# Who loads the ring of the scatter by source, and when the late scatters may start

**Profiler page.** One profiled execution on the slowest core, in us unless ns is written; L12 is line 12 of the kernel. 1 busy time (PEld: TensorE's weight loads), 2 busy tenths in 40 slices (PEclk: granted clock), 3 DMA queues, 4 the chain that ended last, 5 costly groups with the idle time before them and its releaser, 6 DMA issues.

```text
span 6478.4 us, 85825 instructions
## 1 busy us (share of the span) xinstructions
PE 4830.0 (75%) x23849; PEld 3402.0 (53%) x23850; DVE 4652.4 (72%) x5954; ACT 2238.5 (35%) x4540; POOL 2954.1 (46%) x3070
## 2 busy tenths in 40 slices
PE   8826999975888933477774777777778999965558
PEld 4415888864766733233332666666666555851213
DVE  9796776435877879899997888888885000259897
ACT  5623443433554333355552222222205000133334
POOL 0077777777777167786000777777740000000000
PEclk9999999997999955699996888888888999958777
DMA  9993444437899299854233666666641444036674
GB/s 238 266 241 91 140 139 137 140 117 235 287 297 310 97 319 331 272 163 131 70 75 103 217 214 216 218 214 220 219 103 48 151 155 151 30 92 199 184 208 134
DMA packets 719180, 1161.35 MB, mean 179 GB/s; under 512 B 270553, under 2 KB 486082, under 8 KB 704933
## 3 DMA queue, kind: packets, MB, share of 16 engines
q1 hardware_dynamic: 357339, 558.87, 30.6%
q0 software_dynamic: 128608, 306.51, 15.0%
q10 hardware_dynamic: 232938, 292.36, 13.1%
HBM read 672.47 MB, written 484.93 MB: 179 GB/s over the span
## 4 chain that ended last, share of the span: by engine, by line
DVE 31%; PE 29%; POOL 17%; issue 12%; DMA 7%; ACTq 2%; ACT 2%; SPq 1%; DVEq 0%; POOLq 0%
POOL slots_by_block_pair L939 13%; PE psall L1679 8%; PE psall L1531 8%; DVE arena L2233 7%; DVE arena L2242 6%; DVE arena L2207 6%; DMA arena<-table_x,arena 4%; POOL arena L981 3%; PE psall L1612 3%; DVE arena L2296 3%; DVE arena L2439 3%; DMA arena<-counts 1%; ACTq L1127 1%; POOL idle L941 1%; PE psall L1395 1%
## 5 line engine op out<-in xcount | busy, mean ns | idle before, releaser
L981 POOL DMA_INDIRECT arena<-table_x,arena x856 | 958.1, 1119 | 800.5 <-DMA arena<-slots_by_src 524.7
L939 POOL DMA_INDIRECT slots_by_block_pair<-arena x806 | 830.8, 1031 | 580.0 <-DVE arena L1993 314.6
L1589 PE MATMUL psall<-arena 128*65 128x312 f32 (+3 forms) x3000 | 896.3, 435 | 255.9 <-DVE arena L2242 255.9
L970 POOL DMA_INDIRECT slots_by_src<-arena,pos_s x806 | 929.1, 1153 | 256.6 <-issue 225.3
L1612 PE MATMUL psall<-arena 128*125 128x256 f32 x1712 | 578.5, 511 | 350.1 <-DVE arena L2296 350.1
L1138 ACT ACTIVATE arena<-psall 128x250 f32<-128x250 f32 (+2 forms) x1002 | 327.4, 368 | 1459.7 <-PE psall L1624 1048.3
L1531 PE MATMUL psall<-arena 128*128 128x250 f32 x2880 | 655.3, 383 | 186.9 <-DVE arena L2187 87.3
L1589 PEld LDWEIGHTS psall<-arena 128*65 128x65 f32 (+1 forms) x3000 | 348.5, 129 | 803.0 <-DVE arena L2242 485.1
L1504 PE MATMUL psall<-shared_w,arena 128*128 128x256 f32 x3264 | 750.5, 383 | 1.5 <-DVE arena L2142 1.5
L1531 PEld LDWEIGHTS psall<-arena 128*128 128x128 f32 x2880 | 539.9, 192 | 302.7 <-issue 243.2
L1612 PEld LDWEIGHTS psall<-arena 128*125 128x125 f32 x1712 | 438.8, 263 | 466.7 <-DVE arena L2296 370.1
(11 more groups left out here) (327 smaller groups left out, 7231.8 us busy)
## 6 DMA issues: line engine op xcount, KB each, us to landing
arena<-counts SPq DMA_DIRECT2D x375, 312.5 KB, 3.4
arena<-slots_by_src SPq DMA_DIRECT2D x107, 1040.0 KB
filters<-arena ACTq DMA_DIRECT2D x204, 520.0 KB, 2.7
arena<-filters POOLq DMA_DIRECT2D x160, 520.0 KB
slots_by_src<-shared_on SPq DMA_DIRECT2D x8, 9230.0 KB, 80.9
weights_out<-arena ACTq DMA_DIRECT2D x125, 320.0 KB, 3.0
counts<-arena ACTq DMA_DIRECT2D x125, 312.5 KB
weights_in<-arena ACTq DMA_DIRECT2D x125, 312.5 KB
```

Source lines behind the costliest of these rows:

```text
L939: G.indirect_dma_start(slots_c, bass.IndirectOffsetOnAxis(ap=pos_c[:, j, q:q + 1], axis=0), rec_c[:, c, :], None).then_inc(s["scattered_c" ...
L970: G.indirect_dma_start(slots_s, bass.IndirectOffsetOnAxis(ap=pos_s[:, c:c + 1], axis=0), ring_s[:, g % SLOTS, c % TG, :], None).then_inc(r ...
L981: G.indirect_dma_start(hg[:, f % 2, j, :], None, t_x1, bass.IndirectOffsetOnAxis(ap=pay_s[:, f % 2, j, S_IDX:S_IDX + 1].bitcast(I32), axis ...
L1589: last = MM(ps[gat_bank(n, wn, h_, c)][0:F + 1, 0:z - a], rows, g["e1"][:, q % g["RE"], a:z], start=(b == 0), stop=(b == NT - 1))
```

**Old kernel.**

- time, median of 3 (lowest to highest): 6477.75 us (6466.53 to 6479.0)
- the profiled execution: time, span: 6480.12 us, 6478.4 us
- scatter by source (L970): first and last start: 1501.3 us, 3028.3 us
- first build: first matmul (L1531) to the start of the late scatters: 1520 us to 2277 us
- masks and maxima: about 2287 to 2690 us
- first attention: about 2700 to 3490 us
- share of the 16 DMA engines in 1500-1900, 1900-2100, 2140-2275 us: 0.89, 0.93, 0.14
- the same in 2275-2690, 2700-3000, 3050-3300 us: 1.00, 0.54, 0.23

**Task.**

```python
edge_index = jnp.stack([src, dst])
h = jnp.maximum(_layernorm(x, axis=-1), 0.0)
x = x + _L0_gnn_ref(h, edge_index, ...)          # attention: softmax over edges, segment_sum
h = jnp.maximum(_layernorm(x, axis=-1), 0.0)
x = x + _L1_gnn_ref(h, edge_attr_20, ...)
# in _L1_gnn_ref:
filt = jax.nn.silu(rbf @ Wf1 + bf1) @ Wf2 + bf2
msg = x[col] * filt
agg = jax.ops.segment_sum(msg, row, num_segments=x.shape[0])
```

**Patch.** Two edits. `S2_EARLY`, the number of groups whose loads GpSimd issues at the start, goes from 64 to 4, so SyncE loads groups 4 to 105. And GpSimd's wait for the end of the first build, ahead of group 106, is gone; GpSimd then loads groups 106 and 107 and goes on as before.

```diff
-S2_EARLY = 16 * SLOTS
+S2_EARLY = SLOTS
 assert S2_EARLY <= 4 * NT + 7 - SLOTS
 
 S2_LATE = S2_G - 24 * SLOTS
...
             for g in range(S2_G):
                 if g == S2_LATE:
-
-                    pool.wait_ge(s["cb_mm"], 1 + T1)
                     for k in (g, g + 1):
                         own_load(k)
```

**Predicted.** Bounds: VectorE, TensorE and evictions in the first build, then the masks, then VectorE in the first attention. Build about +17 us and attention -10 us gave +7 us, 6485 us, 8 times in 10 between 6463 and 6507.

**Outcome.** Run time stayed within half a per cent, up by 0.16%.

The kernel after takes 6489.47 us (median of 17 runs, 6484.11 to 6499.53), the kernel before 6479.2 us on the same chip (17 runs, 6466.53 to 6489.36). The ratio is 1.0016, 95% interval 1.0009 to 1.0024: slower by about 10 us. The medians lie 0.16% apart, inside the 0.2% that the prediction called no change; the interval reaches past that bound, to 0.24%. The profiled execution of after has a span of 6484.8 us, 6.4 us more than that of before.

What follows compares the result with a forecast made beforehand.

Steps and rivals of the forecast that it cites:

- The end of the scatter: Scatter beside build and masks: late groups start near 2080 us instead of 2277, scatter ends near 2690 instead of 3028.
- Cost of the other feeding: First build: about 60 steps go from 6.25 to 6.67 us, up to 25 us, of which half is counted.
- the slower case: Build pays the whole 0.42 us per step, wait at 2696 stays: +28 us, 6506 us; slower by over 0.2%: 0.35.
- Steps back at the first pace: First build: 8 steps return to the pace beside GpSimd's own loads, 6.25 us a step; -3 us.
- steps newly beside the scatter: First build: some 12 steps with evictions, before free of the scatter, get it at 0.65 us each; +8 us.
- The padded end: End of the first build, without evictions: should not care about the scatter beside it.
- The masks: Masks, 2287 to 2690 us: keep the scatter beside them as before.
- The attention: First attention: 2 us back from VectorE's work and 8 us from the transfer wait at 2696 us; -10 us.
- the middle of the attention: First attention, VectorE full with or without scatter: L2233 falls only from 859 to 852 ns, so 300 us give 2 us.
- The whole: Whole kernel: net +17 - 10 = +7 us, 6485 us, no change that counts; within 0.2%: 0.48.

Runs made afterwards that it cites:

- the first experiments: Wait removed alone, SyncE's feeding alone, whole change with GpSimd slowed, whole change with small SyncE loads; compared on one chip, kernel before 6479.97 us there (35 runs).

**Why the prediction was right, and where it was not.**

**The main cause of the 10 us.** SyncE's queue keeps the ring full, so GpSimd scatters groups 4 to 63 faster and more bytes move beside the first build (314 instead of 289 GB/s). Under that traffic ScalarE's loads of block ends into registers take 3.76 us instead of 3.24 us in the median, and the first 44 of them 155.4 us instead of 131.5 us together; they hold up the evictions, TensorE waits 15.3 us more for cleared banks, and the 61st of the build's 120 steps comes 15.8 us later. With the feeding changed alone it came 14.9 us later, with the wait removed alone 0.0 us. With loads of half as many values the lag was 5.7 us. By its end the build is 13.9 us longer, and the first attention gives 6.2 us back.

**The end of the scatter.** Forecast: late groups from about 2080 us, end near 2690 us. Measured: group 106 at 2079.5 us, last scatter at 2676 us. The forecast took 6.4 us a group from the kernel before where GpSimd feeds itself and 5.5 us where SyncE does; measured were 5.4 us with SyncE's feeding and 6.2 us for the late groups. For those the forecast used 6.4 us without saying so, though they had taken 7.8 us each before, where a part of them ran beside the attention; that this would no longer be so was right.

**Cost of the other feeding: 0.42 us more for each of about 60 steps, 25 us, of which half was counted (12.5 us).** Measured 15.8 us, 0.26 us a step. The rate of 6.67 us a step beside SyncE's loads was read from 200 us of one trace of the kernel before; four traces with the same feeding there (1900-2060 us) give 6.48 to 6.69 us. Counting half was a guess, and it came near by luck. The way it costs was named wrongly in the slower case: "SyncE's loads competing with the evictions' stores". It is the pace, and with short register loads about two thirds of the lag is gone (5.7 us is left of 15.8; at the end of the build 7.3 us of 13.9). No wait of ScalarE up to 1893 us is put down to a store. With SyncE's queue feeding but GpSimd slowed until 44% of the added pace was left, the lag at step 61 was 7.3 us; with SyncE bringing a quarter of the bytes the step came 3.1 us earlier than in the kernel before.

**Steps back at the first pace, -3 us, and steps newly beside the scatter, +8 us.** Measured 15.8 - 8.0 = 7.8 us given back between steps 61 and 96, and 5.9 us lost from 96 to 120. The first term was too small: once SyncE's loads are out, from about 2060 us, the register loads fall to 2.65 us in the median (2060-2130 us; 3.41 us before), and 5.4 of the 7.8 us come back from step 86 on (2061 us before, 2073 us after). By how much exactly stays open, as steps in this part differ by up to 5 us between traces of the same work. Together the build's terms came to +13.9 us where +17 was forecast.

**The padded end, nothing.** Right: 170 matmuls in 40 us with the scatter and without.

**The masks, nothing.** Right: 371.3 us in both.

**The attention, -10 us.** Measured -6.2 us. Nearly all of it is the start, where VectorE's wait for its terms falls from 19.1 to 12.9 us. The size taken for that wait, 26.6 us, was a piece of the chain that names another transfer (`counts`, not the terms), so the third of it that was to go, 8 us, was a third of 19.1 us. The scatter is what makes the difference: the wait is 12.8 us in the run with SyncE's small loads, whose scatter is over 1 us after the last maximum, and 17.1 to 21.5 us in the five others whose scatter is still running there. One of these is the changed kernel with short register loads: its build ends so early that the scatter is still running, and its wait is 18.4 us. That the middle of the attention gives almost nothing back, 2 us, was right. In the run with only the wait removed the scatter ended 45 us after the last maximum, and from there to the end of the attention it still took 758.6 us (758.0 before, 751.8 after).

**The whole.** +7 us was forecast (6485 us), +10.3 us measured between the medians, +6.4 us between the two traces. The two errors of size, 3 us too much in the build and 4 us too much gain in the attention, nearly cancel: that the whole came within 4 us of the forecast is in part luck. The direction and the smallness of the change follow from the sum as it was reasoned.

**What was not seen at all.** The forecast took the scatter beside the first attention for harmless, as VectorE lost nothing. GpSimd can lose everything there: in the trace with only the feeding changed one of its instructions stood for 514 us, and in that of the kernel before with smaller register loads one stood for 443 us. In the first the scatter ended at 3508 us and the gathers began 12 us late; in the second it ended at 3423 us and nothing was lost. The change ends the scatter before the attention and so avoids that. How often the kernel before pays for it is open: on the chip of the first experiments its 35 runs spread from 6465.94 to 6521.17 us, 16 of them above 6485 us, while the 12 runs with the wait removed alone, whose scatter ends at 2728 us, spread from 6468.35 to 6485.85 us; on the chip of the main comparison the kernel before had no such tail. No trace of one of the long runs of before was taken, so that they hold such an instruction is not shown.

**What to carry to other kernels.**

Work that is off the critical path is not free when it is made faster: ask what its bytes will stand beside, and look at the small reads on the queue of the engine that does bound the stage. A register load of a few values can be the longest thing in a loop of evictions, so load only the values that are used; here that was worth 25 us of the whole kernel, over twice what the whole change moved. Take a rate from a stretch only together with its spread between traces: 0.42 us a step was the difference of 30 steps against 32. And be wary of leaving GpSimd's DMA issues beside a stage in which VectorE never pauses; of the three traces with many of them there, two hold a single issue of over 400 us.

**What the runs showed of the hardware.**

A register load of ScalarE from SBUF costs by the value, and by the traffic. Eight values took 3.24 us and four 1.96 us beside the scatter, 0.32 us a value. The Trainium skill, page Runtime: NRT & Kernel Launch, section Instruction fetch mechanics, gives about 200 ns a register for TENSOR_LOAD; it speaks there of registers loaded from HBM, while these come from SBUF. Beside the scatter the traces here show more. Without the scatter it is (2.114 - 1.394) / 4 = 0.18 us, close to the page's figure, though 1.394 us rests on two loads.

The queue that issues a load mattered little against the bytes and their pace. The Trainium skill, page DMA: Bandwidth & Descriptors, section Issuing engines are not separate DMA queues, says that transfers from ScalarE, SyncE and GpSimd run on the same 16 DMA engines and interleave, and that spreading them saves only issue time. The traces agree: SyncE's feeding saved GpSimd 0.9 us a group (6.3 us before, 5.4 us after, over groups 4 to 63), which is what the issue of a load takes on GpSimd's timeline with the gap ahead of it (0.57 and 0.30 us). It was not small here, a seventh of a group's time, and the denser traffic that followed put step 61 of the build 15.8 us back.

GpSimd's indirect DMA instruction takes 0.96 us in the build and 2.6 us in the attention, where VectorE is 100% busy (timeline of GpSimd, kernel before):

```profile
2738.05 2.62 POOL L970 DMA_INDIRECT slots_by_src<-arena,pos_s  x1 [0.30 <-issue]
2740.98 2.62 POOL L970 DMA_INDIRECT slots_by_src<-arena,pos_s  x1 [0.30 <-issue]
2743.61 0.33 POOL L972 MEMSET idle<- 128x256 f32 x1
```

The first two start 2.93 us apart. VectorE repeats a group of three instructions there (L2233 twice, 0.86 us each, and L2242, 1.45 us; 86 groups in 2750-3000 us, overlapping a little, so 2.91 us a group): mostly one indirect DMA gets through in each.

Of the three traces with over a hundred scatters beside the attention (before, the feeding changed alone, before with smaller register loads) two hold one such instruction of 443 or 514 us. The Trainium skill, page SBUF — State Buffer, section SBUF: two separate sides, describes an exclusive lock on a port pair shared by VectorE and GpSimd, held for a whole instruction, with the other engine fully blocked. That GpSimd is held up by VectorE at all fits that. But the added 1.66 us is longer than any one VectorE instruction there (1.45 us), and a block across hundreds of them is more than the page says; no run here took VectorE's instructions apart to show that it is this lock.
